# Routed experts of a vision transformer block: down products one step later, combining products one more, six row buffers

**Profile.** How to read it: one execution, slowest core, us unless ns; L and a number is a source line. 1 busy time by engine, 2 the same in 40 slices (tenths; PEclk the granted TensorE clock), 3 DMA queues, 4 the chain that set the end, 5 groups by cost and what they waited for, 6 DMA issues and landing times.

```text
span 205.5 us, 4168 instructions
## 1 busy us (share of the span) xinstructions
PE 185.8 (90%) x1402; PEld 108.0 (53%) x1402; DVE 109.8 (53%) x324; ACT 97.9 (48%) x202; POOL 56.0 (27%) x84
## 2 busy tenths in 40 slices
PE   0989999999979899999997878999999999999972
PEld 0566743546435436989996323445435535535541
DVE  1144796176767651366782454636736745756231
ACT  2012566547524524342252484765764765666231
POOL 8021776052477155012644411011011010000000
PEclk9999999999969955699999999999999999999999
DMA  6999999999922722800125256355256356320003
GB/s 215 254 352 327 351 352 389 424 423 421 393 86 49 254 67 69 320 2 3 24 60 213 81 174 214 102 212 203 70 193 207 78 188 207 92 112 3 0 3 118
DMA packets 13051, 37.54 MB, mean 183 GB/s; under 512 B 2903, under 2 KB 8678, under 8 KB 10598
## 3 DMA queue, kind: packets, MB, share of 16 engines
q1 hardware_dynamic: 10358, 34.42, 47.1%
q0 software_dynamic: 2672, 2.85, 5.8%
HBM read 29.92 MB, written 7.33 MB: 181 GB/s over the span
## 4 chain that ended last, share of the span: by engine, by line
PE 80%; DMA 6%; DVE 5%; issue 3%; ACT 2%; POOL 2%; SPq 0%; ACTq 0%; DVEq 0%; POOLq 0%
PE bank L1121 29%; PE bank L1088 14%; PE bank L1098 10%; PE bank L1154 6%; PE bank L1216 4%; PE bank L1231 3%; PE bank L1350 3%; PE bank L1222 3%; DMA routed_rows<-disp,dest 3%; PE bank L1320 2%; PE bank L1108 2%; DMA tok_raw<-w_tok_in 2%; DMA xs<-routed_rows,slot_row 1%; PE bank L1238 1%; PE bank L1202 1%
## 5 line engine op out<-in xcount | busy, mean ns | idle before, releaser
L1121 PE MATMUL bank<-w_all,xe 128*32 x88 | 39.8, 595 | 2.3 <-DVE h L1063 1.5
L1121 PE MATMUL bank<-gate_up,xe 128*32 128x512 f32 x264 | 40.0, 595 | 0.0
L1098 PE MATMUL bank<-tok_raw,xraw 128*111 128x256 f32 (+1 forms) x72 | 20.2, 430 | 6.0 <-DMA tok_raw<-w_tok_in 4.8
L649 ACT ACTIVATE gate_up<-w_all 128x1024 f32 x23 | 23.9, 1047 | 3.0 <-DVE slot_row L1017 1.9
L642 POOL DMA_INDIRECT xs<-routed_rows,slot_row x11 | 11.0, 998 | 49.7 <-DVE select L1071 32.8
L1121 PE MATMUL bank<-w_all,hT 128*32 x88 | 21.0, 382 | 0.8 <-ACT hT L649 0.8
L1121 PEld LDWEIGHTS bank<-w_all,xe 128*32 128x32 f32 x88 | 8.8, 109 | 24.0 <-issue 24.0
L1121 PE MATMUL bank<-down,hT 128*32 128x256 f32 x264 | 21.2, 382 | 0.0
L629 POOL DMA_INDIRECT routed_rows<-disp,dest x12 | 16.6, 1386 | 16.7 <-DVE dest L993 10.7
L859 DVE COPY down<-w_all 128x1024 f32 x22 | 14.4, 698 | 11.6 <-issue 11.6
L1098 PEld LDWEIGHTS bank<-tok_raw,xraw 128*111 128x111 f32 (+1 forms) x72 | 12.7, 186 | 12.0 <-DMA tok_raw<-w_tok_in 5.4
(11 more groups left out here) (154 smaller groups left out, 378.9 us busy)
## 6 DMA issues: line engine op xcount, KB each, us to landing
w_all<-w_exp_in SPq DMA_DIRECT2D x8, 1536.0 KB, 18.3
gate_up<-w_exp_in SPq DMA_DIRECT2D x10, 1024.0 KB, 5.0
routed_rows<-zeros SPq DMA_DIRECT2D x1, 5304.0 KB, 25.6
xraw<-x_in SPq DMA_DIRECT2D x6, 333.0 KB, 7.2
sh_raw<-w_sh_in SPq DMA_DIRECT2D x1, 1536.0 KB, 10.6
tok_raw<-w_tok_in SPq DMA_DIRECT2D x2, 384.0 KB, 4.6
out_dram<-result SPq DMA_DIRECT2D x2, 296.0 KB, 2.8
rest_raw<-w_qkv_in SPq DMA_DIRECT2D x1, 384.0 KB, 8.5
```

Of the source, the lines that this page charges most:

```text
L649: return nc.scalar.activation(dst, src, ACT.Copy)
L1098: last = nc.tensor.matmul(ps_embed(g), xraw[:, g, k, 0:n], tok_w[:, k], start=(k == 0), stop=(k == KF - 1), skip_group_check=True)
L1121: last = nc.tensor.matmul(dst[lane], left(k)[:, lane], first(k) if j == 0 else others[j - 1](k), start=(k == 0), stop=(k == chunks - 1), s ...
```

**Timings so far.**

| what | value |
|---|---|
| time, median of 3 | 207.42 us |
| the profiled execution: its time, and its span in the trace | 207.29 us, 205.5 us |
| TensorE busy, whole span | 185.8 us (90%) |
| TensorE busy, 128 to 191 us (the loop in its steady part) | 63.0 of 63.0 us |
| TensorE busy, 191 to 200 us and 200 to 206 us | 7.83 and 1.36 us |
| VectorE and ScalarE busy, 128 to 191 us | 35.8 and 40.0 us |
| TensorE waits from 100 us to the end | 6.0 us in six waits |
| piece of the chain for the four transposes of the middle values | 0.59 us |
| granted clock from 100 to 200 us | 1.00 |

**Task.**

```python
logits = xt @ gate_w.T
_, idx = jax.lax.top_k(logits + beta, K)                  # K = 2 of E = 8
probs = jax.nn.sigmoid(jnp.take_along_axis(logits, idx, axis=-1))
c = jnp.zeros((B, E), xt.dtype).at[jnp.arange(B)[:, None], idx].add(probs)
g = jnp.einsum('bh,ehm->bem', xt, gate_proj_w)            # H = 256, M = 512
u = jnp.einsum('bh,ehm->bem', xt, up_proj_w)
h = jax.nn.silu(g) * u
eo = jnp.einsum('bem,emh->beh', h, down_proj_w)
combined = jnp.einsum('beh,be->bh', eo, c)
```

**Patch.** All three engines run one more step. In step i TensorE now does gate and up of quad i, down of quad i-2, the transposes of quad i-1, combining of quad i-3, and the turning of quad i+2. ScalarE copies the second half of the weights ahead of the waits for TensorE, and y_hi of quad i-2 ahead of hT of quad i-1. VectorE builds the 0/1 matrix two steps later, so the rows of a quad are held longer, and XS goes from 4 to 6 buffers. The number of instructions of each kind on TensorE is the same.

```diff
--- before.py
+++ after.py
@@ -62,7 +62,7 @@
 AT_COEF = HID
 AT_TOK = HID + EXPERTS
 PER_EXPERT = CAP // SLOTS
-XS = 4
+XS = 6
 
 
 def tokens_of(g):
@@ -777,13 +777,13 @@
             second = weights_of(1, 1)
             lane_at.append(weights_of(1, 2))
             act.wait_ge(downed, UNITS)
-            for i in range(QUADS + 1):
+            for i in range(QUADS + 2):
                 if i == 0:
                     copy(lane_gu[1][0][:, 0:KH * MID], w_all[:, bass.ds(second, KH * MID)]).then_inc(second_gate, 1)
                 elif i + 1 < QUADS:
                     lane_at.append(weights_of(i + 1, 2))
-                if i >= 1:
-                    lane_down_copy(i - 1, lane_at[i - 1])
+                if 2 <= i:
+                    lane_down_copy(i - 2, lane_at[i - 2])
                 if i + 1 < QUADS:
                     lane_gate_up(i + 1, 0, lane_at[i + 1])
                 if i == 0:
@@ -795,19 +795,19 @@
                     else:
                         act.wait_ge(mid_l, UNITS)
                     nc.scalar.activation(silu_t[:], ps_tgate, ACT.Silu).then_inc(silu_t_ready, 1)
-                if i >= 1:
+                if i >= 1 and i + 1 < QUADS:
+                    lane_gate_up(i + 1, 1, lane_at[i + 1])
+                if i >= 2:
+                    act.wait_ge(rows_ps, i - 1)
+                    if i >= 4:
+                        act.wait_ge(combined, i - 3)
+                    copy(y_hi[i % 2][:], ps_rows).then_inc(y_h, 1)
+                if 1 <= i <= QUADS:
                     b = (i - 1) % 2
                     act.wait_ge(hT_ps, i)
                     if i >= 3:
                         act.wait_ge(rows_ps, i - 2)
                     copy(hT[b][:], ps_hT).then_inc(hT_ready, 1)
-                if i >= 1 and i + 1 < QUADS:
-                    lane_gate_up(i + 1, 1, lane_at[i + 1])
-                if i >= 1:
-                    act.wait_ge(rows_ps, i)
-                    if i >= 3:
-                        act.wait_ge(combined, i - 2)
-                    copy(y_hi[b][:], ps_rows).then_inc(y_h, 1)
                 if i + 2 < QUADS:
                     slots_copy(i + 2)
 
@@ -1048,8 +1048,8 @@
                 elif i + 1 < QUADS:
                     lane_at.append(weights_of(i + 1, 3))
                     second_at.append(weights_of(i + 1, 1))
-                if i >= 1:
-                    lane_down_copy(i - 1, second_at[i - 1], lane_at[i - 1])
+                if i >= 2:
+                    lane_down_copy(i - 2, second_at[i - 2], lane_at[i - 2])
                 if i + 1 < QUADS:
                     lane_gate_up(i + 1, 0, lane_at[i + 1])
                 if i == 0:
@@ -1064,15 +1064,15 @@
                                                    ALU.mult).then_inc(h_mid_ready, 1)
                 if i >= 1 and i + 1 < QUADS:
                     lane_gate_up(i + 1, 1, lane_at[i + 1])
-                if i < QUADS:
-
-                    if i >= 2:
-                        dve.wait_ge(combined, i - 1)
-                    nc.vector.tensor_scalar(select[b][:], token_ids[:], xs[i % XS][:, AT_TOK:AT_TOK + 1], None,
+                if i >= 2:
+
+                    if i >= 4:
+                        dve.wait_ge(combined, i - 3)
+                    nc.vector.tensor_scalar(select[b][:], token_ids[:], xs[(i - 2) % XS][:, AT_TOK:AT_TOK + 1], None,
                                             ALU.is_equal).then_inc(select_ready, 1)
-                if i >= 1:
-                    dve.wait_ge(y_h, i)
-                    nc.vector.tensor_tensor(y_lo[1 - b][:], ps_rows, y_hi[1 - b][:].bitcast(F32),
+                if i >= 2:
+                    dve.wait_ge(y_h, i - 1)
+                    nc.vector.tensor_tensor(y_lo[b][:], ps_rows, y_hi[b][:].bitcast(F32),
                                             ALU.subtract).then_inc(y_l, 1)
                 if i + 1 < QUADS:
                     coefficient(i + 1)
@@ -1325,7 +1325,7 @@
 
             pe.wait_ge(d_experts, 16 * EXPERTS)
             places = [None] * QUADS
-            for i in range(QUADS + 2):
+            for i in range(QUADS + 3):
                 b = i % 2
                 if i < QUADS:
                     places[i] = place_of(i)
@@ -1343,6 +1343,11 @@
                         pe.wait_ge(mid_ready, UNITS)
                     gate_or_up(i, 0, ps_tgate, places[i]).then_inc(gate_ps, 1)
                     gate_or_up(i, 1, ps_tup, places[i]).then_inc(up_ps, 1)
+                if 2 <= i <= QUADS + 1:
+                    pe.wait_ge(hT_ready, i - 1)
+                    if i >= 3:
+                        pe.wait_ge(y_l, i - 2)
+                    down_rows(i - 2, places[i - 2]).then_inc(rows_ps, 1)
                 if 1 <= i <= QUADS:
                     pe.wait_ge(h_mid_ready, i)
                     pe.wait_ge(xe_ready, min(i + 2, QUADS))
@@ -1350,19 +1355,18 @@
                         last = nc.tensor.transpose(ps_hT[:, m * P:(m + 1) * P], h_mid[1 - b][:, m * P:(m + 1) * P],
                                                    id_sb[:])
                     last.then_inc(hT_ps, 1)
-                if i >= 2:
-                    pe.wait_ge(y_l, i - 1)
-                    pe.wait_ge(select_ready, i - 1)
-                    if i < QUADS + 1:
+                if i >= 3:
+                    pe.wait_ge(y_l, i - 2)
+                    pe.wait_ge(select_ready, i - 2)
+                    if i < QUADS + 2:
                         for c in range(2):
-                            last = combine(i - 2, c)
+                            last = combine(i - 3, c)
                         last.then_inc(combined, 1)
                     else:
                         for c in range(2):
-                            combine(i - 2, c).then_inc(combined, 1)
-                if 1 <= i <= QUADS:
+                            combine(i - 3, c).then_inc(combined, 1)
+                if i >= 1 and i + 2 < QUADS:
                     pe.wait_ge(hT_ready, i)
-                    down_rows(i - 1, places[i - 1]).then_inc(rows_ps, 1)
                 if i + 2 < QUADS:
                     turn_x(i + 2)
 
```

**Predicted.** TensorE was taken to bound the steady loop; 1.2 to 1.8 us over nine steps plus 1.3 to 1.8 at the end sum to 2.5 to 3.6; 207.42 less 3.2 gives 204.2 us, between 202.3 and 206.5.

**Effect.** Change in run time: +1.5%.

The kernel became slower: 210.53 us (median of 10, 208.47 to 215.16) against 207.79 us (median of 10) for the kernel before. The ratio is 1.0151, with a 95% interval of 1.0082 to 1.022. Medians are of all runs, while every ratio with an interval leaves out the slow runs (more than 1.5% above the fastest of the same kernel), so it can differ from the quotient of the medians. The profiled execution took 209.26 us, its span is 207.5 us.

The account below looks back on a forecast made before the run.

Parts of the forecast that it names:

- lane products that stand side by side: In each of nine steps, down beside gate and up: 64 products take 5.30 us against 5.43 apart, 0.13 us less.
- cheaper row transposes: In each of nine steps, row transposes follow the combining products: 0.30 us instead of 0.37, up to 0.07 less.
- at the end: End of the loop: combining products of the quad before cover TensorE's waits; with gaps around them, 1.3 to 1.8 us gained.
- the moved wait for hT: Start of the loop: the wait for hT stays, now ahead of the row transposes, and costs or gains nothing.
- the waits for y_lo: Loop end: two TensorE waits, 1.3 us in all; combining products (1.09 us) cover y_hi and y_lo (0.83 us), other work the earlier wait.
- The rival it named: Down weights or hT hold TensorE 1 us in each of nine steps, giving 213 us; called unlikely, slower given 0.04.

**Why the prediction was wrong.**

The prediction said that the kernel could only gain, because no product was added: 1.2 to 1.8 us from lane products that stand side by side and from cheaper row transposes, and 1.3 to 1.8 us at the end, for 204.2 us (202.3 to 206.5). Measured were 210.53 us, 1.0151 times the kernel before. In the profiled executions the loop, from the first gate and up products to the end of the last combining products, grew from 85.82 to 89.52 us: TensorE's work fell by 1.6 us and its waits grew by 5.3 us.

**The main cause is a register load on TensorE's sequencer, and the step that failed is the one that gave the moved wait for hT no price.** The prediction said that the wait for hT, the copy of the transposed middle values, would now stand ahead of the row transposes, and put that at nothing. Each step loads the address of lane 1's weights into a register just ahead of gate and up. In the kernel before, the last wait ahead of that load, for hT, had the down products (1.86 us) behind it, and the load was made while they worked: at 141.6 us, 1.4 us before the row transposes that precede it in the program. The change took the down products away from there and left only two short transposes behind the wait. The load then began at 147.9 us, when hT ended at 147.84, and TensorE stood idle 0.43 us ahead of gate and up in each steady step. With only the load moved directly ahead of the wait, the step fell from 7.70 to 7.19 us; directly behind the wait it stayed at 7.70 us. With the load moved to right behind gate and up of the quad before, the loop fell from 89.52 to 84.78 us and the ratio to the kernel before from 1.0151 to 1.0001. That is 4.7 us of loop, more than the whole loss.

**The second cause is at the end.** The prediction priced there only the waits for y_lo, the low part of the down products' rows, and these terms held: both waits, 1.3 us, are gone. It had no term for the copies of the down weights at that place. They have one set of buffers, which comes free only when the down products before are done. In the steady part a whole gate and up (3.57 us) covers the copies; at the end there is no gate and up left, and the last two down products waited 1.7 us for a copy that ScalarE starts behind hT. With free buffers for quad 9 and the copies made earlier, both waits went and the loop fell by another 1.9 us, to 82.85 us; which of the two did how much is not shown.

**What held, and what was luck.** In the kernel with the change TensorE's work in the loop fell by 1.6 us, within the 1.2 to 1.8 predicted, but the two parts of a step's gain were off in opposite ways: gate, up and down side by side took 5.37 us against 5.43 apart, 0.06 us less where 0.13 was expected, and the row transposes 0.23 against 0.37 us, 0.14 us less where up to 0.07 was expected. With the load moved, the 64 lane products took the expected 5.30 us. With both faults mended the loop is 3.0 us below the kernel before, close to the 3.2 us predicted for the whole, and the ratio is 0.9807. That agreement is partly luck too: TensorE's work fell by 2.2 us (79.99 against 82.21 us), more than predicted, and a smaller miss took some of it back. The prediction moved one wait for hT (0.8 us) at the start to the row transposes at no price, but it occurs twice now, 1.4 us in all, as no combining products stand in front of it yet for the first two quads.

**The rival it named** was the down weights or hT coming late in each of nine steps at 1 us each, for 213 us, and it found this unlikely because ScalarE and VectorE have room: 40 and 36 of 63 us busy. In the steady part neither came late: the copy hT began 0.04 us after the transposes that it copies, and no wait is named by the down weights there; they came late only in the last two down products, 0.8 us each.

**What to carry to other kernels.**

When products are reordered, look at what each semaphore wait has behind it: here 1.86 us of products behind the last wait hid a register load and its address arithmetic, and two short transposes didn't. Try a register load ahead of the wait that precedes it in the program; here moving it was worth 4.7 us of loop. When a stage is moved one step later, write down the last steps, in which nothing follows that covered its weight copies, and count the buffers there; and where a row names a releaser that the code does not wait for at that place, look for the sequencer's own instructions in the trace.

**What the runs showed of the hardware.**

A register load in TensorE's list took 0.30 us and the arithmetic behind it 0.15 us by the trace. A second load in each step made the step 0.64 us longer in the kernel after the change, where it was exposed, and 0.05 us longer in the kernel before, where products covered it. VectorE's load of the same kind took 0.53 us and ScalarE's 0.28 us.

The kernel after the change with two such loads in each step lost more than the loads. At quads 2 and 3 TensorE stood 1.27 us ahead of gate and up, and the granted clock then fell to 0.50, the 1.2 GHz level, from 128 to 131 us. Busy time and granted clock of TensorE in three stretches of that run:

```profile
126.00:128.00 2.00, 0.73 (x6) 0.98 0.95 328
128.00:132.00 4.00, 4.00 (x27) 0.59 0.21 86
132.00:134.00 2.00, 2.00 (x36) 1.00 0.00 0
```

(stretch, length, busy time and matmuls, granted clock, DMA share, GB/s). The products of gate and up took 1.06 us each at that level, against 0.59 at the full clock, and the 64 products of the step 7.06 us instead of 5.37, at quad 2 and again at quad 3. Quad 0 had it too: its 32 products took 5.14 us instead of 3.68. Together that is about 4.8 us. In the kernel after the change, with waits of 0.7 to 0.8 us ahead of gate and up at quads 2 and 3, the 64 products took 5.37 us. The length of the one wait does not explain it: in that kernel TensorE stood 1.59 us ahead of gate and up of quad 1, and the 32 products behind it took 3.64 us, at the full clock. What made the clock fall is not shown. The Trainium skill, TensorE: Matmul & The Clock Gate, Part 1, gives these two levels, 1.2 and 2.4 GHz; the trace agrees with its granted clock of 0.50 and 1.00.
